# A conditional S5 block on eight cores: two transposes of the unit matrix behind each matmul of the prefix's B product

## The chip, the cores and the metric

The kernel runs on all 8 cores of one Trainium2 chip (two dies of four cores). Every core has its own engines: TensorE (PE, matmuls; PEld is its loading of weights), VectorE (DVE), ScalarE (ACT), GpSimd (POOL) and SyncE (SP, which here issues the transfers). The time is the device time in microseconds of the slowest core. Three runs of the kernel before gave 150.24, 150.43 and 150.45 us; the median is 150.43.

## The reference

Input x has 4 sequences of 1024 tokens and 512 features, with one condition vector t for each sequence. All arithmetic is in float32.

```python
mod = t @ Wm + bm
shift_a, scale_a, gate_a, shift_ff, scale_ff, gate_ff = split(mod, 6)
u = ln(y) * (1 + scale_a) + shift_a              # ln over the 512 features
# S5: a diagonal complex recurrence with 128 states
Lam_bar = exp((Lam_re + 1j * Lam_im) * exp(log_step))
Bu = u @ (((Lam_bar - 1) / Lam)[:, None] * (B_re + 1j * B_im)).T
xs = scan over the tokens: xs[l] = Lam_bar * xs[l-1] + Bu[l]
a_y = 2 * real(xs @ (C_re + 1j * C_im).T) + D_diag * u
y = y + gate_a * a_y
scale_c, shift_c = split(t @ Wc + bc, 2)
y_mod = (ln(y) * (1 + scale_c) + shift_c) * (1 + scale_ff) + shift_ff
out = y + gate_ff * (gelu(y_mod @ W1 + b1) @ W2 + b2)    # 2048 hidden units
```

## The kernel before, in words

Two cores share a sequence and each owns 512 tokens, 4 tiles of 128. The recurrence runs over all tokens of a sequence, so a core also needs the state in which the 512 tokens ahead of its own leave it. Each core works that out alone, from a second input called the prefix (the first half of its sequence, in reverse order; its weight is zero on a first core). There is no traffic between cores. This prefix goes through layer norm, scaling by A1 (the modulation 1 + scale_a) and the product with B; VectorE then weighs the result with a table of powers and sums it over the tokens, which gives the state.

The order on every engine is written out by hand; an engine runs its list from top to bottom and waits on semaphores. On PE the list begins with 56 transposes of the unit matrix (line 618, `BEFORE_DATA`), which need only the table `small`. Then come the transposes of the prefix (lines 545 and 631, 16 of them into banks 4 to 7), in between the product of the condition with A1's weights (line 582) and its transposes into columns (line 590), and then the stage that is changed, the prefix's B product:

```python
            def pre_b_products(k):
                for c in range(2):
                    pe.wait_ge(pre_u_ready, max(k, c) + 1)
                    last = nc.tensor.matmul(bank[PRE_B[c]][:], b_raw[:, k, c], pre_u[:, k],
                                            start=(k == 0), stop=(k == KD - 1))
                    if k == KD - 1:
                        last.then_inc(pre_b_done, 1)
```

It is called for k from 0 to 3 (line 635): for each chunk of 128 features one matmul with the real part of B (c = 0, into bank 4) and one with the imaginary part (bank 5), 512 tokens wide, in float32. The four inputs `pre_u` come from ScalarE (line 854), which scales the turned prefix out of the banks.

Behind the stage on PE stand, in this order: the rows of modulation S1 (line 572), the transposes of the core's own normalized tokens, two tiles that VectorE normalizes and two that ScalarE normalizes (line 641), between them the S1 rows turned into columns (line 596) as soon as ScalarE has copied them (line 864), the rows of the gate (line 572 again), the B product of the own tokens (line 562), the transposes of C (line 663), the skip products (line 673), the C products (line 678) as soon as VectorE has the states, the modulations of the feed-forward part (line 606), the transposes of y (line 685), and from about 52 us on the feed-forward products, where each value is split in a high and a low part and a product is three matmuls (lines 720, 721, 729 for W1 and 536 to 538 for W2). The second half of the own tokens' recurrence runs on VectorE beside that.

ScalarE normalizes two own tiles (line 861) after the statistics of x that VectorE makes (lines 1120 to 1128), then copies the S1 rows. VectorE adds the S1 columns (line 1081), then weighs the prefix's product in banks 4 and 5 (lines 1160 to 1164). SyncE has issued the first loads at once, in one queue; behind the A1 rows, the S1 rows and the gate rows it issues the loads of W1 and W2 (lines 377 to 384).

Bank 0, `bank[A1_BANKS[0][0]]`, holds half of the A1 rows until ScalarE has copied them (line 843), and later the own tokens' transposes (line 641). `unit` is the 128x128 unit matrix in `small`, and `tile(n)` is the columns from 128 n to 128 n + 127.

Of the kernel before, what the change touches and what calls it, by code (L numbers as in the profile page):

```python
# [102 lines left out]
def build(nc, gate_row, x_in, prefix_in, cond_in, cond_row_in, small_in, mod_in, rows_in, b_in, c_in, w1_in, w2_in, out):  # L103
    with ExitStack() as ctx:
# [69 lines left out]
        bank = [ctx.enter_context(nc.psum_tensor(f"bank{m}", [P, TOK], F32)) for m in range(8)]  # L174
# [57 lines left out]
        def tile(i):  # L232
            return slice(i * P, (i + 1) * P)
# [40 lines left out]
        OWN_B, PRE_B = ((0, 1), (2, 3)), (4, 5)  # L274
        C_BANK = 6
        BEFORE_DATA = 56
        A1_BANKS, S1_BANKS, GATE_BANKS = ((0, 1), (2, 3)), (6, 7), (6, 7)
        PRE_ON_VECTOR, X_ON_VECTOR, X_ON_SCALAR = range(HTILES, TILES), range(HTILES), range(HTILES, TILES)
        FF_ROW_BANK, FF_COL_BANK = 0, 1
# [254 lines left out]
        def _(pe):  # L534
# [5 lines left out]
            unit = small[:, SM_UNIT:SM_UNIT + P]  # L540
# [7 lines left out]
# [5 lines that stand above are left out]
                                            start=(k == 0), stop=(k == KD - 1))  # L553
                    if k == KD - 1:
                        last.then_inc(pre_b_done, 1)

            def own_b_product(h, c, ks=range(KD)):

                extra = 1 if h == 0 else 0
                for k in ks:  # L560
                    pe.wait_ge(u1_ready, h * KD + max(k, 1) + 1)
                    last = nc.tensor.matmul(bank[OWN_B[h][c]][:, 0:HTOK + extra], b_raw[:, k, c], u1_half(k, h, extra),  # L562
                                            start=(k == 0), stop=(k == KD - 1))
                    if k == KD - 1:
                        last.then_inc(b_done, 1)
# [51 lines left out]
            pe.wait_ge(small_loaded, 16)  # L617
            for n in range(BEFORE_DATA):
                nc.tensor.transpose(bank[A1_BANKS[0][1]][:, tile(n % KD)], unit, unit)  # L619
# [14 lines left out]
            for k in range(KD):  # L634
                pre_b_products(k)
# [800 lines left out]
```

## Time and profile before

| | |
|---|---|
| median of three runs | 150.43 us (150.24 to 150.45) |
| span of the profiled execution, slowest core | 164.4 us (the cores: 163.5 to 164.4) |
| mean granted clock of its cores | 0.831 to 0.836 |
| PE busy | 155.3 us, 94% |
| DVE, ACT, POOL busy | 92.7, 71.2, 42.9 us |

The profile is of one execution, a single run of its own, and the page gives its span (from the first to the last instruction of a core) and no other time for it. That span is longer than the runs' median, so times of stages below are those of the profiled execution and not of the timed ones. The granted clock is a share of TensorE's full speed. A float32 matmul shows as two records, a transpose as one. The duration of a matmul record is modelled and includes its latency, so the pace of PE is read from the distance of starts, not from durations.

### The profile page before, as it was taken

Reading aid. Unit: us, or ns where it says so; the run is one execution under the profiler, and the core shown is the slowest. Engines: PE = TensorE matmul, PEld = TensorE weight load, DVE = VectorE, ACT = ScalarE, POOL = GpSimd, SP = SyncE. Lnnn points to the kernel's source line nnn. Section 1 sums busy time; section 2 is a strip of 40 time slices with the busy share of each in tenths; the row PEclk is TensorE's granted clock in tenths of the full one; section 3 lists DMA queues with packets and bytes.
Section 4 is the critical chain, followed back from the end, with each engine's and each line's share of the span. In section 5 each row is a group of like instructions: output and inputs, shape, how many; then the busy total and the mean of one; then the engine's idle time right before and its main releaser. Section 6 shows DMA issues by size and latency. Waiting matters only on the chain.

```text
span 164.4 us, 2321 instructions; the slowest of 8 cores (163.5 to 164.4 us)
## 1 busy us (share of the span) xinstructions
PE 155.3 (94%) x824; PEld 126.4 (77%) x824; DVE 92.7 (56%) x266; ACT 71.2 (43%) x154; POOL 42.9 (26%) x73
## 2 busy tenths in 40 slices
PE   2988999999999999999999999999999999999990
PEld 2976436687328998976999998898899899899970
DVE  2878995889577689996496276332131111442053
ACT  3385437887116774560546492432123222222210
POOL 2360854000600865333144330000000094000011
PEclk9999988888888888888888888888888888888888
DMA  7899999999999922970500000000000400021003
GB/s 120 235 305 309 364 327 339 330 296 338 336 327 353 291 60 68 319 191 4 124 0 4 0 0 0 0 0 4 0 0 1 64 4 0 0 92 37 0 0 128
DMA packets 6539, 22.07 MB, mean 134 GB/s; under 512 B 768, under 2 KB 2560, under 8 KB 4736
## 3 DMA queue, kind: packets, MB, share of 16 engines
q1 hardware_dynamic: 6384, 21.80, 43.5%
q8 instruction: 6, 0.10, 0.2%
q10 hardware_dynamic: 144, 0.13, 0.2%
q14 instruction: 5, 0.04, 0.1%
HBM read 20.87 MB, written 1.05 MB: 133 GB/s over the span
## 4 chain that ended last, share of the span: by engine, by line
PE 89%; DMA 4%; DVE 3%; SPq 1%; ACT 1%; issue 1%; ACTq 0%
PE bank L720 11%; PE bank L729 10%; PE bank L721 10%; PE bank L536 10%; PE bank L537 10%; PE bank L538 10%; PE bank L678 5%; PE bank L562 5%; PE bank L552 5%; DMA prefix<-h_prefix 4%; PE bank L606 3%; PE bank L572 1%; PE bank L641 1%; PE bank L685 1%; PE bank L673 1%; PE bank L545 1%
## 5 line engine op out<-in xcount | busy, mean ns | idle before, releaser
L969 DVE TENSOR_TENSOR h_lo<-bank,h_hi 128x256 fp32r<-128x256 f32 (+1 forms) x29 | 12.8, 442 | 51.6 <-ACT h_hi L799 51.6
L720 PE MATMUL bank<-u_hi,w_hi 128*128 128x256 f32 (+1 forms) x120 | 35.2, 320 | 0.3 <-ACT u_hi L805 0.3
L439 POOL TENSOR_TENSOR w_lo<-w_raw,w_hi 128x512 fp32r<-128x512 f32 x16 | 22.5, 1410 | 45.9 <-ACT w_hi L799 35.4
L721 PE MATMUL bank<-u_hi,w_lo 128*128 128x256 f32 (+1 forms) x120 | 34.3, 312 | 0.0
L720 PEld LDWEIGHTS bank<-u_hi,w_hi 128*128 128x128 f32 x120 | 26.3, 219 | 2.5 <-issue 1.0
L721 PEld LDWEIGHTS bank<-u_hi,w_lo 128*128 128x128 f32 x120 | 26.3, 219 | 1.6 <-issue 0.3
L537 PE MATMUL bank<-w_lo,h_hi 128*128 128x512 f32 x62 | 26.9, 434 | 0.0
L536 PE MATMUL bank<-w_hi,h_hi 128*128 128x512 f32 x62 | 26.9, 434 | 0.0
L799 ACT ACTIVATE h_hi<-bank 128x256 fp32r<-128x256 f32 (+1 forms) x29 | 11.6, 400 | 35.3 <-PE bank L538 35.2
L538 PE MATMUL bank<-w_hi,h_lo 128*128 128x512 f32 x62 | 26.8, 432 | 0.0
L933 ACT ACTIVATE bank<-bank,small 128x256 f32<-128x256 f32 (+1 forms) x30 | 13.9, 462 | 26.0 <-PE bank L729 25.2
L729 PE MATMUL bank<-u_lo,w_hi 128*128 128x256 f32 (+1 forms) x120 | 22.0, 313 | 0.0
L729 PEld LDWEIGHTS bank<-u_lo,w_hi 128*128 128x128 f32 x120 | 19.0, 220 | 0.4
L799 ACT ACTIVATE w_hi<-w_raw 128x512 fp32r<-128x512 f32 x32 | 18.6, 624 | 0.5 <-DMA w_raw<-h_w 0.5
L538 PEld LDWEIGHTS bank<-w_hi,h_lo 128*128 128x128 f32 x62 | 13.6, 219 | 2.8
L536 PEld LDWEIGHTS bank<-w_hi,h_hi 128*128 128x128 f32 x62 | 13.6, 220 | 1.6
L537 PEld LDWEIGHTS bank<-w_lo,h_hi 128*128 128x128 f32 x62 | 13.5, 218 | 1.6
L969 DVE TENSOR_TENSOR w_lo<-w_raw,w_hi 128x512 fp32r<-128x512 f32 x16 | 11.5, 718 | 0.8
L619 PE MATMUL bank<-small 128*128 128x128 f32 x56 | 8.7, 333 | 2.9 <-DMA small<-h_small 2.9
L619 PEld LDWEIGHTS bank<-small 128*128 128x128 f32 x56 | 8.4, 177 | 2.9 <-DMA small<-h_small 2.9
L433 POOL TENSOR_TENSOR row_b<-ff_row,row_b 128x512 f32<-128x512 f32 x1 | 1.3, 1283 | 35.1 <-DMA ff_row<-ff_gate_row 35.1
L562 PE MATMUL bank<-u,b_raw 128*128 128x257 f32 (+1 forms) x32 | 9.5, 444 | 0.0
(171 smaller groups left out, 194.4 us busy)
## 6 DMA issues: line engine op xcount, KB each, us to landing
mod_w<-h_mod SPq DMA_DIRECT2D x7, 1024.0 KB, 18.5
w_raw<-h_w SPq DMA_DIRECT2D x7, 1024.0 KB, 19.9
prefix<-h_prefix SPq DMA_DIRECT2D x4, 256.0 KB, 4.6
x<-h_x SPq DMA_DIRECT2D x4, 256.0 KB, 10.5
w_raw<-h_w SPq DMA_DIRECT2D x1, 768.0 KB, 21.7
b_raw<-h_b SPq DMA_DIRECT2D x1, 512.0 KB, 9.9
c_nat<-h_c SPq DMA_DIRECT2D x1, 512.0 KB, 16.4
b_raw<-h_mod SPq DMA_DIRECT2D x1, 512.0 KB, 9.1
```

The costliest lines, as they stand in the source:

```text
L439: return nc.gpsimd.tensor_tensor(o, a, b, ALU.subtract)
L536: nc.tensor.matmul(dst, w_hi, v_hi, start=first, stop=False)
L537: nc.tensor.matmul(dst, w_hi, v_lo, start=False, stop=False)
L538: return nc.tensor.matmul(dst, w_lo, v_hi, start=False, stop=last)
L562: last = nc.tensor.matmul(bank[OWN_B[h][c]][:, 0:HTOK + extra], b_raw[:, k, c], u1_half(k, h, extra), start=(k == 0), stop=(k == KD - 1))
L619: nc.tensor.transpose(bank[A1_BANKS[0][1]][:, tile(n % KD)], unit, unit)
L720: nc.tensor.matmul(hidden(step), w1_hi[g][:, k, part], u_hi[:, k, tokens(step)], start=(j == 0), stop=False)
L721: nc.tensor.matmul(hidden(step), w1_lo[g][:, k, part], u_hi[:, k, tokens(step)], start=False, stop=False)
L729: last = nc.tensor.matmul(hidden(step), w1_hi[g][:, k, part], u_lo[:, k, tokens(step)], start=False, stop=(j == KD - 1))
L799: return nc.scalar.activation(o, a, ACT.Copy)
L933: nc.scalar.activation(hidden(step), hidden(step), ACT.Gelu_apprx_tanh, bias=small[:, SM_B1 + f:SM_B1 + f + 1]).then_inc(gelu_done, 1)
L969: return nc.vector.tensor_tensor(o, a, b, op)
```

## The change

A constant `BETWEEN = 2`, and behind each matmul of the prefix's B product as many transposes of the unit matrix, into columns 0 to 255 of bank 0. Nobody reads what they write.

```diff
         BEFORE_DATA = 56
+        BETWEEN = 2
         A1_BANKS, S1_BANKS, GATE_BANKS = ((0, 1), (2, 3)), (6, 7), (6, 7)
...
                     if k == KD - 1:
                         last.then_inc(pre_b_done, 1)
+                    for n in range(BETWEEN):
+                        nc.tensor.transpose(bank[A1_BANKS[0][0]][:, tile(n)], unit, unit)
```

## Rows read from the trace of the kernel before

**Rows 1.** The page: span, busy time, and the granted clock in 40 slices.
```profile
span 164.4 us, 2321 instructions; the slowest of 8 cores (163.5 to 164.4 us)
PE 155.3 (94%) x824; PEld 126.4 (77%) x824; DVE 92.7 (56%) x266; ACT 71.2 (43%) x154; POOL 42.9 (26%) x73
PEclk9999988888888888888888888888888888888888
```
**Rows 2.** The list of the cores: span and mean granted clock.
```profile
core 4: 164.4 us, clock 0.836
...
die 0 (median of its cores): 163.7 us, clock 0.835
die 1 (median of its cores): 163.9 us, clock 0.835
```
**Rows 3.** The chain of waits: start, us on the chain, what.
```profile
12.57 1.06 PE bank L545 x8
...
15.23 0.22 PE bank L590 x2
15.45 0.45 PE bank L631 x4
...
16.80 7.78 PE bank L552 x16
24.57 1.19 PE bank L572 x8
...
26.97 0.53 PE bank L596 x4
...
29.74 2.33 PE bank L562 x8
...
39.96 4.20 PE bank L678 x8
44.16 4.34 PE bank L606 x32
...
159.88 0.28 PE bank L538
160.18 0.77 DVE x L969 x2
```
**Rows 4.** All waits of PE: for whom, us in total, times, longest.
```profile
PE bank L619 <- DMA small<-h_small: 2.9, 1, 2.9
PE bank L545 <- DVE prefix L984: 1.0, 1, 1.0
PE bank L552 <- ACT pre_u L802: 0.7, 1, 0.7
PE bank L720 <- ACT u_hi L805: 0.3, 1, 0.3
```
**Rows 5.** The timeline of PE's weight loads: start, us, what, idle before.
```profile
18.16 0.19 PEld L552 LDWEIGHTS bank<-pre_u,b_raw 128*128 128x128 f32 x1 [0.24 <-issue]
18.59 0.19 PEld L552 LDWEIGHTS bank<-pre_u,b_raw 128*128 128x128 f32 x1 [0.24 <-issue]
...
22.30 0.22 PEld L552 LDWEIGHTS bank<-pre_u,b_raw 128*128 128x128 f32 x1 [0.31 <-issue]
22.82 0.22 PEld L552 LDWEIGHTS bank<-pre_u,b_raw 128*128 128x128 f32 x1 [0.30 <-issue]
```
**Rows 6.** Windows of L552, then L619: length, PE busy (records), clock, DMA.
```profile
16.80:20.77 3.97, 3.97 (x10) 1.00 1.06 371
20.77:24.57 3.80, 3.80 (x8) 0.81 1.00 326
...
2.90:7.70 4.80, 4.78 (x23) 1.00 1.05 235
7.70:11.60 3.90, 3.88 (x35) 1.00 0.96 301
```
**Rows 7.** The timelines of ACT (two rows) and of DVE (one).
```profile
24.04 1.52 ACT L805 ACTIVATE y<-x,shift_ln,rstd 128x512 f32<-128x512 f32 x2
25.89 0.60 ACT L799 ACTIVATE ff_rows<-bank 128x512 f32<-128x512 f32 x1 [0.33 <-PE bank L572]
...
27.54 0.17 DVE L1081 TENSOR_REDUCE mcol<-bank 128x4 f32<-128x16 f32 x1 [1.71 <-PE bank L596]
```
**Rows 8.** The modulation weights' tile: its issues, and from issue to landing.
```profile
L351 SPq DMA_DIRECT2D mod_w<-h_mod x7: 432/591/7367, 3.5 to 12.5; - x7
...
DMA to landing us min/median/max: 9.0/18.5/27.2
```

## The prediction

> **What bounds the kernel now.** I read the head of the page first. The matrix engine is busy in 94% of a span of 164.4 us, and the row of the granted clock falls from nines to eights in the sixth of forty slices and never comes back [rows 1]. The list of the cores says that this is no mishap of one of them: both dies stand at a mean of 0.835, the core shown at 0.836 [rows 2]. The chain of waits comes next. From 12.57 us, where the last tile of the prefix is normalized and PE takes over, to 160.2 us, where VectorE gates the last tile, nearly every piece is PE's own, end to start [rows 3]. PE's waits then say how much slack it has: 0.7 us ahead of the prefix's B product, 0.3 us ahead of the first hidden tile, and otherwise only the two at the start [rows 4]. So in this execution a microsecond more on PE anywhere behind 16.80 us is a microsecond more at the end, unless one of these waits gets shorter, and the changed place lies behind the longer of them.
>
> The stage itself is line 552: 7.78 us for eight float32 matmuls, sixteen records [rows 3]. Is it PE that limits it, or its waits? The weight loads answer: one starts with each record, 0.43 us apart before 20.77 us (18.16, 18.59) and 0.52 us apart behind it (22.30, 22.82) [rows 5], and the granted clock is 1.00 in the one stretch and 0.81 in the other [rows 6]. The spacing goes with the clock, so the array sets the pace and there is no hole in which an added instruction could lie. (The "issue" behind these rows is idle time of the weight loader, which waits for the matmul to move on; the matmul row itself is busy throughout, 3.97 of 3.97 and 3.80 of 3.80 us.)
>
> **The change, part by part.** It adds two transposes behind each of 4 x 2 matmuls: sixteen instructions, no wait, no signal, no DMA. The target is a bank that ScalarE read last for the A1 rows, well before the stage, and that PE writes next in the transposes of x, in its own order; so nobody new waits for the bank. Nothing is removed and nothing is moved past another queue.
>
> Price of a pair at the upper clock: two transposes of 128x128 stand between others on the chain and take 0.22 us, and four take 0.45 us [rows 3], 0.11 us each. At 0.81 four take 0.53 us, so a pair costs 0.265 us. Eight pairs are 8 x 0.22 = 1.76 us at the upper clock and 8 x 0.265 = 2.12 us at the lower. Their weight loads cost nothing more at those rows, where each transpose also has a load of its own. Bounds: below, zero, if something else were late there anyway. Above, the transposes of the unit matrix ahead of the data, the very instruction that is added: 23 records in 4.80 us at their slowest, 0.21 us each, 35 in 3.90 us later, 0.11 us each [rows 6]; sixteen at 0.21 us are 3.3 us. I take 0.11, since the stage runs long after that slow stretch, at the clock of the other.
>
> In the profiled execution the clock falls 3.97 us into the stage. Pairs behind the fall cost 0.265, and if it falls at the same moment, all the added work is pushed behind it: 1.76 / 0.8125 = 2.17 us. I expect 164.4 + 2.1 = 166.5 us if a profile is taken in the same condition.
>
> **From the profile to the median.** The median is 150.43 us, 14.0 us below the span of the one profiled execution, so it was not timed under these clocks. If the clock had stayed at 1.00 from 20.77 us to the end of PE at 160.2, the span would shorten by 0.1875 x 139.4 = 26.1 us, to 138.3. The timed executions lie between: about half of the loss is gone if nothing lies around the span, all of it if some 12 us do. Either way the early part most likely ran at the upper clock, and then one cover is there that the profile does not show. The product that follows (S1 rows, line 572) is copied by ScalarE at 25.89 us; ScalarE normalizes x until 24.04 + 1.52 = 25.56 and has waited only 0.33 us [rows 7]. That normalizing hangs on VectorE's statistics of x, not on PE. At the upper clock the B product's 3.80 us behind the fall shrink by 0.71 us and the S1 rows' 1.19 us by 0.22 us; the rows would be ready at 24.96, 0.60 us before ScalarE is free. So of 1.76 us the first 0.60 are hidden by ScalarE's normalizing, and 1.16 us remain: ScalarE's copy, then PE's four transposes of line 596, then VectorE, which has already waited 1.71 us for them [rows 7], all move together. If that cover is gone, 1.76 us remain; with the profile's clock, 2.1.
>
> Does anything farther on take in the rest? The modulation weights of line 606 land by 12.5 + 27.2 = 39.7 us [rows 8]. PE reaches that line at 44.16 us here; at the upper clock throughout it would get there at 23.86 + 0.8125 x 19.59 = 39.8, not before the data. VectorE's states in between hang on the S1 columns and so move with the change. The DMA requests that SyncE issues behind the S1 rows slip by as much, but PE waits for no DMA after the first load [rows 4]. So I forecast 150.43 + 1.16 = **151.6 us**; the likeliest case's own range is 151.4 (a little more cover) to 152.6 (the profile's clock, +2.1).
>
> **The rivals.** *The clock stays up longer (faster).* The first dense float32 stage begins at 16.80 us and the clock falls in it. Two light transposes of a matrix that is nearly all zeros, 0.22 us beside 0.86 us, thin it out by a fifth. The price of a fall that comes later is 0.1875 us for each us, so 1.76 us are earned back when it is put off by 9.4 us, to 30.2 us, the beginning of the own B product at 29.74. Put off to the C product at 39.96 us [rows 3] it saves 0.1875 x 19.2 = 3.6 us, net -1.84: 148.6 us. For it: the fall sits in exactly this stage on the core shown. Against it: the stage keeps four fifths of its density, the own B product is of the same kind, and a hundred microseconds of dense products follow. The Trainium skill's page "TensorE: Matmul & The Clock Gate", Part 1, speaks for it: a limiter driven by current takes a whole die to 13/16 once three of its cores run dense matmuls, and it depends on the data, operands of only zeros or ones not tripping it. The trace agrees with the level, 0.81 on both dies [rows 2, 6], but holds no stage that tells whether light work in between defers it. I give it 0.16.
>
> *It is hidden (no change).* If in the timed executions VectorE's and ScalarE's work on x ends 1.2 us later against PE than I put it, all 1.76 us lie beside it: 150.4 us. For it: at a higher clock PE is earlier and the others are not, and the waits of PE in the profile are those of a slow PE. Against it: it needs three times the slack that the rows give. 0.13.
>
> *The clock drops (much slower).* If transposes pull PE down to the lower of its levels, 1.2 GHz, the eight matmuls take 0.86 us more each and the transposes 0.21: 6.9 + 3.3 = 10.2 us, about 160 us. If only the transposes are slow, 153.8 us. Against it: 56 transposes and nothing else ran from 2.9 to 11.6 us, and it was during them that their spacing halved [rows 6], so transposes alone brought the clock from 1.2 to 2.4 GHz. The same page's Part 4 says the opposite, that the fast clock does not engage in transpose mode; by that sentence diluting the stage with them is a risk, and these rows differ from it. 0.05 for both.
>
> **How the numbers follow.** The forecast has 0.64, the clock staying up 0.16, hidden 0.13, the drop 0.05, and 0.02 are for what I did not think of. About 0.2%, 0.3 us, is what a measurement of this kernel tells from no change. Slower by more than that: 0.64 + 0.05 and half of the rest, 0.70. Within it: 0.13. Faster: 0.17, with the other half. The range leaves out most of the faster case and of the drop: 149.9 to 153.0 us.
>
> **What would show it.** Right: in the changed profile line 552's stage grows from 7.78 to about 9.5 to 9.9 us with sixteen new records at 0.11 to 0.13 us, the chain is still PE's throughout, and ScalarE's idle time ahead of the S1 copy grows from 0.33 us. Wrong: a fall of the clock that lies 10 us or more behind 20.77 (the faster rival), records of the B product 0.86 us apart (the drop), or PE waiting behind the S1 rows with the end unmoved (hidden). If the median moves by 2.1 us and not by 1.2, the cover on ScalarE was not there.

## The result, and the profile after

The changed kernel took 151.35 us (151.12 to 151.56, four runs) beside 150.37 us of the kernel before, timed with it: a ratio of 1.0072 (95% interval 1.0056 to 1.0087), 0.84 to 1.31 us more, 0.98 by the medians. Forecast were 151.6 us. The kernel before, however, has two very different times, and which of them it takes goes by the chip or the occasion: 150.4 us here, 165.8 to 167.5 us in every execution on the three chips that the experiments used, where its clock falls as in the profile ahead of the prediction. There the change has another effect altogether, and that is what the experiments are mostly about. On such a chip the changed kernel kept its clock in two executions and lost it on two of the eight cores in two others, and the ratio given for that run is of the two that kept it.

The head of the page of the changed kernel (where the kernel before took 150.4 us), busy time, the clock, and the chain by engine (it could be followed back to 32.99 us only, so its shares do not add up to the span):

```profile
span 149.4 us, 2353 instructions; the slowest of 8 cores (148.6 to 149.4 us)
PE 140.1 (94%) x840; PEld 113.3 (76%) x840; DVE 94.4 (63%) x266; ACT 70.8 (47%) x154; POOL 42.4 (28%) x73
PEclk9999999999999999999999999999999999999998
PE 60%; DVE 13%; ACT 2%; issue 1%; ACTq 0%
```

The clock stays up to the end, where [rows 1] have it fall in the sixth slice. This execution took 151.23 us in all, so 1.8 us lie around its span. The stage on PE's timeline, start, us, what (the distance of two starts is the pace):

```profile
16.48 1.10 PE L553 MATMUL bank<-pre_u,b_raw 128*128 128x512 f32 x2 [0.70 <-ACT pre_u L805]
17.42 0.38 PE L558 MATMUL bank<-small 128*128 128x128 f32 x2
17.64 1.02 PE L553 MATMUL bank<-pre_u,b_raw 128*128 128x512 f32 x2
...
24.97 0.38 PE L558 MATMUL bank<-small 128*128 128x128 f32 x2
25.28 1.06 PE L575 MATMUL bank<-mod_w,cond 128*32 128x512 f32 x8
...
38.63 3.88 PE L681 MATMUL bank<-c_gated,z 128*128 128x512 f32 x8 [0.37 <-DVE z L972]
```

A pair stands in the list for 17.64 - 17.42 = 0.22 us, as the pair of [rows 3] did; the stage is 25.28 - 16.48 = 8.80 us long. What follows it on ScalarE, and then on VectorE:

```profile
23.72 1.53 ACT L808 ACTIVATE y<-x,shift_ln,rstd 128x512 f32<-128x512 f32 x2
26.48 0.60 ACT L802 ACTIVATE ff_rows<-bank 128x512 f32<-128x512 f32 x1 [1.23 <-PE bank L575]
...
27.85 0.17 DVE L1084 TENSOR_REDUCE mcol<-bank 128x4 f32<-128x16 f32 x1 [2.35 <-PE bank L599]
```

These are the lines of [rows 7] after the change. ScalarE is free at 25.25 us and waits 1.23 us for the S1 rows. Had PE come 1.76 us earlier, it would have come 0.53 us before ScalarE was free: so much of the added work is covered, and 1.23 us show. PE's waits, of all [rows 4] lists:

```profile
PE bank L553 <- ACT pre_u L805: 0.7, 1, 0.7
PE bank L546 <- DVE prefix L987: 0.6, 1, 0.6
PE bank L723 <- ACT u_hi L808: 0.4, 1, 0.4
PE bank L681 <- DVE z L972: 0.4, 1, 0.4
```

One is new, 0.4 us at line 681, the first C product, for VectorE's states: at the higher clock PE catches up with VectorE, which has worked almost without a break since the S1 columns came at 27.85 us. So what delays the S1 columns delays PE there.

### The profile page after: what moved, and what is told of

Same layout as the page of the kernel before. It is cut to its first block, busy times and chain, and to the rows that moved or that the text cites. A ratio compares the mean times of both kernels' runs of the same rounds, so it can differ in the third digit from the quotient of the medians.

```text
span 149.4 us, 2353 instructions; the slowest of 8 cores (148.6 to 149.4 us)
## 1 busy us (share of the span) xinstructions
PE 140.1 (94%) x840; PEld 113.3 (76%) x840; DVE 94.4 (63%) x266; ACT 70.8 (47%) x154; POOL 42.4 (28%) x73
## 4 chain that ended last, share of the span: by engine, by line
PE 60%; DVE 13%; ACT 2%; issue 1%; ACTq 0%
PE bank L723 9%; PE bank L724 9%; PE bank L732 9%; PE bank L537 8%; PE bank L538 8%; PE bank L539 8%; DVE z L972 4%; PE bank L681 4%; DVE w_lo L972 3%; PE bank L609 2%; DVE z L1218 2%; DVE x L972 2%; PE bank L688 1%; DVE h_lo L972 1%; ACT h_hi L802 1%
## 5 line engine op out<-in xcount | busy, mean ns | idle before, releaser
L723 PE MATMUL bank<-u_hi,w_hi 128*128 128x256 f32 (+1 forms) x120 | 31.8, 295 | 0.4 <-ACT u_hi L808 0.4
L724 PE MATMUL bank<-u_hi,w_lo 128*128 128x256 f32 (+1 forms) x120 | 31.1, 290 | 0.0
L723 PEld LDWEIGHTS bank<-u_hi,w_hi 128*128 128x128 f32 x120 | 22.8, 190 | 2.6 <-issue 1.0
L537 PE MATMUL bank<-w_hi,h_hi 128*128 128x512 f32 x62 | 24.4, 394 | 0.0
L538 PE MATMUL bank<-w_lo,h_hi 128*128 128x512 f32 x62 | 24.4, 394 | 0.0
L539 PE MATMUL bank<-w_hi,h_lo 128*128 128x512 f32 x62 | 24.1, 389 | 0.0
L724 PEld LDWEIGHTS bank<-u_hi,w_lo 128*128 128x128 f32 x120 | 22.9, 191 | 1.4 <-issue 0.2
L732 PEld LDWEIGHTS bank<-u_lo,w_hi 128*128 128x128 f32 x120 | 16.9, 192 | 0.3
L972 DVE TENSOR_TENSOR w_lo<-w_raw,w_hi 128x512 fp32r<-128x512 f32 x16 | 15.1, 946 | 0.5
L553 PE MATMUL bank<-pre_u,b_raw 128*128 128x512 f32 x16 | 8.3, 598 | 0.7 <-ACT pre_u L805 0.7
```

The source lines that it names most:

```text
L537: nc.tensor.matmul(dst, w_hi, v_hi, start=first, stop=False)
L538: nc.tensor.matmul(dst, w_hi, v_lo, start=False, stop=False)
L539: return nc.tensor.matmul(dst, w_lo, v_hi, start=False, stop=last)
L723: nc.tensor.matmul(hidden(step), w1_hi[g][:, k, part], u_hi[:, k, tokens(step)], start=(j == 0), stop=False)
L724: nc.tensor.matmul(hidden(step), w1_lo[g][:, k, part], u_hi[:, k, tokens(step)], start=False, stop=False)
L732: last = nc.tensor.matmul(hidden(step), w1_hi[g][:, k, part], u_lo[:, k, tokens(step)], start=False, stop=(j == KD - 1))
```

## The experiments

**Is the kernel before different at the clock of the timed runs?** The kernel before, without an edit, profiled again:

```diff
(no line changed)
```

> The kernel before, unchanged, for a profile at the clock of the timed runs. Cover theory: granted clock near 1.00 throughout, span near 148.4 us (149.4 less the 1.0 by which the medians differ), the B product 6.9 us long, and ScalarE not waiting at all ahead of the S1 copy (idle 0, against 1.23 us in the changed kernel): the copy starts about 0.6 to 1.0 us earlier against the start of the B product than in the changed kernel, while the B product ends 1.76 us earlier. Rival (the shortfall arises later, in VectorE's stage from 50 to 70 us): the S1 copy is 1.76 us earlier, and the difference shrinks only behind 50 us. Second rival (a clock that is lower in the kernel before even when timed): mean clock clearly under 0.99.

Here it took 166.32 us (165.97 to 167.10, ten runs), at a mean clock of 0.83 in the profiled one. So the second rival named there is what came, in a way that none of the theories had: the same kernel took 150.4 us on the forecast's occasion. Head of the page, and windows (from and to, length, PE busy, clock, DMA share, GB/s):

```profile
span 164.5 us, 2321 instructions; the slowest of 8 cores (163.1 to 164.5 us)
PEclk9999988888888888888888888888888888888886
20.50:21.00 0.50, 0.50 (x2) 1.00 1.03 328
21.00:21.50 0.50, 0.50 (x2) 0.86 0.93 360
21.50:22.00 0.50, 0.50 (x2) 0.81 1.28 393
```

The page agrees with [rows 1, 6]: the clock falls inside the B product, 4.0 us behind its first matmul (17.08 us on this core) and 3.8 to 4.8 us on the eight cores, and never rises again. A fall from which nothing comes back is what the prediction's 14 us between span and median were. A slack of the kernel before at the full clock could not be read here.

The clocks of the single cores, which are on record for every execution from here on, show more: the two cores that share a sequence (0 and 1, 2 and 3, 4 and 5, 6 and 7) always fall or keep their clock together, and the pairs do so apart from each other. In two of these ten executions one pair kept it, with spans of 148.9 to 150.3 us beside about 164. Of the kernel before's 53 executions on the three chips 198 of 212 pairs fell. The time is that of the slowest core, so one fallen pair is enough for the long time.

**One transpose.**

```diff
-        BETWEEN = 2
+        BETWEEN = 1
```

> One transpose behind each of the eight matmuls instead of two: 0.88 us of added work. Cover theory with a cover of 0.6 to 0.8 us: 0.1 to 0.3 us over the kernel before (150.5 to 150.7 us), and 0.88 us under the changed kernel less what is still hidden. Rival (a fixed share of the added work is taken up somewhere, 0.98 of 1.76): 0.49 us over, 150.9 us.

On the same chip: 166.91 us, ratio 1.0051 (1.0031 to 1.0071). The clock falls in the profiled execution as before, and the eight transposes cost 0.5 to 1.2 us by the interval; at the lower clock they are 8 x 0.13 = 1.06 us. That tells nothing of the cover. For the clock one transpose does something already: of the 32 pairs of its eight executions 20 fell, where 110 of 112 fell in the kernel before on this chip. But at least one pair fell each time. The fall in the profile, on a core whose stage starts at 17.32 us:

```profile
21.00:21.50 0.50, 0.50 (x3) 0.96 1.04 328
21.50:22.00 0.50, 0.50 (x2) 0.81 0.97 303
```

**Four transposes.**

```diff
-        BETWEEN = 2
+        BETWEEN = 4
```

> Four transposes behind each matmul: 3.52 us of added work. Cover theory: the cover is used up by the first 0.6 to 0.8 us, so 2.7 to 2.9 us over the kernel before (153.1 to 153.3 us). Rival (a fixed share): 1.96 us over, 152.3 us.

Beside 166.31 us of the kernel before: 153.46 us (153.20 to 155.52), ratio 0.9251 (0.9213 to 0.9289). The 153.1 to 153.3 us of the cover theory came out nearly, but the question was another one now: with 32 useless transposes the kernel is 7.5% faster there, since the clock does not fall to 0.81 on any core.

```profile
PEclk9996899999999999999999999999999999999999
12.91 1.94 PE L546 MATMUL bank<-small,prefix 128*128 128x128 f32 x8 [2.20 <-DVE prefix L987]
30.46 0.60 ACT L802 ACTIVATE ff_rows<-bank 128x512 f32<-128x512 f32 x1 [2.98 <-PE bank L575]
```

The dip in the clock's row is another matter: on this core PE had waited 2.20 us for the normalized prefix, and its next eight transposes started at half pace, eight in 1.94 us where [rows 3] have 1.06, the lower of the two levels. That execution took 155.36 us; another took 155.52, and the other four 153.2 to 153.6.

**The same sixteen, elsewhere.**

```diff
                 w2_products(step - LAG)
+                if step == 20:
+                    for n in range(16):
+                        nc.tensor.transpose(bank[2][:, tile(n % 2)], unit, unit)
```

> The same sixteen transposes of the unit matrix, in one block and in the middle of the feed-forward products (behind the W2 products of step 20, into a bank that is free by then), none in the B product. Cover theory: nothing covers PE there, so the whole 1.76 us shows, 152.1 us. Rival (transposes cost less than 0.11 us each wherever they stand, or the end takes up a fixed share): about 1.0 us, 151.4 us.

168.19 us, ratio 1.0125 (1.0107 to 1.0142), so 1.8 to 2.4 us more than 166.31, with the clock fallen all the same. At 0.81 sixteen are 16 x 0.13 = 2.1 us, as their starts show (128.3 to 130.3 us for the first fifteen distances):

```profile
L772 PE MATMUL bank<-small x16: 301/306/306, 128.3 to 130.3; 128*128 128x128 f32 x16
```

Where PE alone sets the pace, the whole price shows. Transposes that come long after the fall do not lift the clock again.

**The change itself, on such a chip.**

```diff
(the changed kernel, no further edit)
```

> The changed kernel again, beside the kernel before, on whichever chip this is. Dilution theory (the B product at full density is what makes the clock fall, and light transposes in between prevent it; whether the clock falls at full density differs from chip to chip): where the kernel before takes 166 us at 0.83, this one keeps 1.00 and takes 151 to 152 us; where before takes 150.4 us, 151.4. Rival (two are not enough, it takes four): where before takes 166 us, this one takes about 168 us at 0.83. Rival (the chip's condition of the moment sets the clock and the kernel has no part in it): both kernels show the same clock.

On a second chip, where the kernel before takes 166.34 us: 151.74 and 152.24 us in two executions, 168.15 and 168.62 us in two others. The ratio, of the first two alone, is 0.9138 (0.9112 to 0.9164). In each of the two others cores 0 and 1 fell, to 0.83 to 0.84 in the mean, and the other six kept 0.99 or more: 2 of 16 pairs, where 61 of 68 fell in the kernel before on this chip. So neither the dilution theory nor its rival is right as it stood: two transposes behind each matmul prevent most of the falls, not all. The profiled execution is one of those that kept the clock:

```profile
span 149.9 us, 2353 instructions; the slowest of 8 cores (149.4 to 149.9 us)
PEclk9999999999999999999999999999999999999999
```

The two others lie 1.8 and 2.3 us over the kernel before, about the 2.1 us that the prediction gave for the fallen clock. They left no trace beside the spans and clocks of their cores.

**In one block.**

```diff
             for k in range(KD):
                 pre_b_products(k)
+            for n in range(32):
+                nc.tensor.transpose(bank[A1_BANKS[0][0]][:, tile(n % 2)], unit, unit)
```

> Thirty-two transposes of the unit matrix in one block behind the B product, as many as four behind each matmul, but none in between. Dilution theory: the B product is as dense as before, so where the kernel before falls to 0.81 this one falls at the same place, 20 to 21 us, and takes 166.3 + 32 x 0.13 less a cover of some tenths, about 170 us; on a chip where before does not fall, 153.2 us. Rival (any light work or later start of what follows prevents the fall): clock 1.00 and about 153.3 us.

170.80 us, ratio 1.0290 (1.0242 to 1.0338), the clock as in the kernel before, on all eight cores each time:

```profile
PEclk9999988888888888888888888888888888888886
```

As many transposes as in the run with four, all behind the stage, and the fall is there. It comes 3.8 to 4.3 us behind the stage's first matmul, ahead of all of them, so they can't have a part in it.

**Other data.**

```diff
-                        nc.tensor.transpose(bank[A1_BANKS[0][0]][:, tile(n)], unit, unit)
+                        nc.tensor.transpose(bank[A1_BANKS[0][0]][:, tile(n)], prefix[:, 0, tile(n)], unit)
```

(with `BETWEEN = 4`)

> Four transposes behind each matmul as in the run that kept the clock, but of a tile of the normalized prefix instead of the unit matrix (the result of these transposes is read by nobody). If it is the pauses in the float32 products that count: clock 1.00, about 153.4 us. If it is the near-zero data of the unit matrix that count: the clock falls as in the kernel before, about 170 us where before takes 166.

153.74 us, ratio 0.9237 (0.9213 to 0.9261), the clock kept on all cores. So it does not take the unit matrix in both operands: the first is now a normalized tile. The second is the unit matrix still, as a transpose needs it, so what two dense operands would do is not shown. ScalarE's wait is that of the run with four:

```profile
28.87 0.60 ACT L802 ACTIVATE ff_rows<-bank 128x512 f32<-128x512 f32 x1 [2.97 <-PE bank L575]
```

**Three transposes.**

```diff
-        BETWEEN = 2
+        BETWEEN = 3
```

> Three transposes behind each matmul. Dilution theory: clock 1.00; 8 x 0.11 = 0.88 us over the changed kernel, 152.3 us, and 0.88 us below the one with four. If the threshold lies between two and four this one may fall: about 168.5 us.

153.01 us in the mean of two executions (152.68, 153.34), ratio 0.9200 (0.9166 to 0.9234): kept in both, on all cores.

```profile
28.82 0.60 ACT L802 ACTIVATE ff_rows<-bank 128x512 f32<-128x512 f32 x1 [2.10 <-PE bank L575]
```

**Which part of the stage?** Three kernels on a third chip, beside 166.19 us of the kernel before. First, three transposes behind the first four matmuls alone:

```diff
-        BETWEEN = 2
+        BETWEEN = 3
...
-                    for n in range(BETWEEN):
+                    for n in range(BETWEEN if k < 2 else 0):
```

> Three transposes behind each of the first four matmuls of the B product and none behind the last four: twelve, 1.32 us. Theory A (the clock falls after about 4 us of unbroken dense float32 products; breaking the run is enough): the unbroken rest is 3.4 us, so clock 1.00 where the kernel before falls, ScalarE idle about 0.8 us ahead of the S1 copy, and a time 0.44 us under the changed kernel's kept executions, about 151.3 us. Theory B (the share of light work over the whole stage counts): twelve are fewer than the sixteen that only hold half of the time, so it falls in most executions, about 167.5 us. On a chip where before takes 150.4 us, about 151.2.

151.65 us (151.51 to 152.84, four runs), ratio 0.9140 (0.9082 to 0.9197). It kept the clock in all four, with fewer transposes than the change has, which speaks against a share over the whole stage. The last four matmuls run without a break, from 21.85 us:

```profile
PEclk9999999999999999999999999999999999999998
17.02 1.10 PE L553 MATMUL bank<-pre_u,b_raw 128*128 128x512 f32 x2 [0.70 <-ACT pre_u L805]
17.95 0.49 PE L558 MATMUL bank<-small 128*128 128x128 f32 x3
...
21.85 3.60 PE L553 MATMUL bank<-pre_u,b_raw 128*128 128x512 f32 x8
```

Second, the same behind the last four alone:

```diff
-                    for n in range(BETWEEN):
+                    for n in range(BETWEEN if k >= 2 else 0):
```

(with `BETWEEN = 3`)

> Three transposes behind each of the last four matmuls and none behind the first four. Theory A: the first four matmuls are 3.4 us without a break, short of the 3.9 us at which the clock fell, so clock 1.00 and about 151.3 us; Theory B: as the kernel with them in the first half, a fall in most executions, 167.5 us. A third theory, that the fall is set off by the stage's first 2 us and only comes 4 us later: this one falls at 20 to 21 us and the one with the first half thinned does not.

167.64 us (167.61 to 167.79, three executions), each 1.4 to 1.6 us over the kernel before, about the price of twelve transposes at the lower clock (12 x 0.13); 10 of 12 pairs fell. The theory of the whole stage's share falls with this run and the last one: the same twelve keep the clock in the first half and do not in the second. The theory of a run's length is not tried by it, as the expectation had one matmul too few: the first transposes come behind the fifth, and the run ahead of them is 4.4 us long and not 3.4. The third theory's forecast came. On the core shown the stage begins at 16.70 us, the first transposes come at 21.07, and the clock falls in the window that begins with them:

```profile
16.70 4.53 PE L553 MATMUL bank<-pre_u,b_raw 128*128 128x512 f32 x10 [0.69 <-ACT pre_u L805]
21.07 0.54 PE L558 MATMUL bank<-small 128*128 128x128 f32 x3
...
21.00:21.50 0.50, 0.50 (x5) 0.89 0.96 360
```

The first row is ten records, five matmuls without a break. Third, eight in one block behind the fourth matmul:

```diff
-                    for n in range(BETWEEN):
-                        nc.tensor.transpose(bank[A1_BANKS[0][0]][:, tile(n)], unit, unit)
+                    for n in range(8 if (k, c) == (1, 1) else 0):
+                        nc.tensor.transpose(bank[A1_BANKS[0][0]][:, tile(n % 2)], unit, unit)
```

> Eight transposes in one block behind the fourth matmul, none elsewhere: 0.88 us, of which 0.5 us are covered, so 0.35 us over a kernel before that keeps its clock. Theory A (unbroken run): two runs of 3.4 us with 0.9 us between, clock 1.00, 150.7 us. Theory B (share of light work): as few as one behind each matmul, which fell in every execution, so it falls, 167 us.

167.31 us, ratio 1.0067 (1.0045 to 1.0089): fallen, in 19 of 20 pairs. The stage starts at 17.20 us, PE runs only transposes from 20.70 to 21.58, and the fall comes at the end of them, about 21.5 us by the second window's mean of 0.82. So it came behind a run of 3.5 us, which the theory of a run's length held to be too short:

```profile
17.20 3.67 PE L553 MATMUL bank<-pre_u,b_raw 128*128 128x512 f32 x8 [0.70 <-ACT pre_u L805]
20.70 1.05 PE L558 MATMUL bank<-small 128*128 128x128 f32 x8
21.58 4.38 PE L553 MATMUL bank<-pre_u,b_raw 128*128 128x512 f32 x8
...
21.00:21.50 0.50, 0.50 (x7) 1.00 1.02 328
21.50:22.00 0.50, 0.50 (x4) 0.82 0.80 303
```

**Eight, at the very beginning.** As many as in the last, four behind each of the first two matmuls:

```diff
-        BETWEEN = 2
+        BETWEEN = 4
...
-                    for n in range(BETWEEN):
+                    for n in range(BETWEEN if k < 1 else 0):
```

> Four transposes behind each of the first two matmuls of the B product, none elsewhere: eight, as many as in the block in the middle that fell. Theory (what sets off the fall is how dense the first 2 to 3 us of the stage are, and it comes 4 us after the stage's start): clock 1.00 where the kernel before falls, and 0.88 us of which 0.5 are covered, 150.7 us, the fastest of all. Rival (six dense matmuls behind the thinned part are enough to set it off later): the clock falls, at about 22 us instead of 20 to 21, and the time is 167 us; if the thinned part only shifts it, it falls in a part of the executions, as with two behind each.

151.24 us (150.83 to 152.21, six executions) beside 166.13 us, ratio 0.9111 (0.9067 to 0.9155), the clock kept in all six. It is the second chip again, where the change itself kept it in two of four.

```profile
PEclk9999999999999999999999999999999999999998
16.98 1.10 PE L553 MATMUL bank<-pre_u,b_raw 128*128 128x512 f32 x2 [0.69 <-ACT pre_u L805]
17.91 0.60 PE L558 MATMUL bank<-small 128*128 128x128 f32 x4
...
19.65 5.32 PE L553 MATMUL bank<-pre_u,b_raw 128*128 128x512 f32 x12
...
26.09 0.60 ACT L802 ACTIVATE ff_rows<-bank 128x512 f32<-128x512 f32 x1 [0.34 <-PE bank L575]
```

Six matmuls without a break, from 19.65 us on, 5.2 us, do not bring the clock down, nor do the dense stages behind them. Eight transposes behind the first two are enough, and the same eight behind the fourth matmul are not. So on these chips the way in which the stage begins decides about the fall. How much of its beginning counts stays open: the change too has eight transposes in the stage's first 4.4 us (those behind the first four matmuls), and lost 2 of 16 pairs on this chip where this kernel lost none of 24, too few to tell the two apart. This one has the lowest ratio of those run on a chip where the clock falls, though its interval overlaps that of the kernel with three behind the first four; where the kernel before takes 150.4 us it was not tried.

## Why the prediction was right, and where it was not

**Price of the added work: right.** 0.22 us a pair at the upper clock, 8 pairs, 1.76 us; the trace has 0.22. Where nothing covers them sixteen cost 1.8 to 2.4 us at the lower clock, forecast 2.1.

**The cover on ScalarE: right, a little smaller.** Forecast were 0.60 us hidden and 1.16 left. The waits ahead of the S1 copy, in kernels that kept the clock, are 0.34 us with 8 transposes, 0.77 with 12, 1.23 with 16, 2.10 with 24 and 2.98 with 32: 0.11 us for each, and zero at about 5 transposes, that is 0.53 us of cover and 1.23 us left, inside the measured 0.84 to 1.31. PE meets the same delay at line 681, where it waits 0.4 us for VectorE in each of these kernels: from the stage's first matmul to that line's it is 21.27 us with 8, 22.15 with 16 and 23.91 with 32. No trace of the kernel before with its clock up is at hand, so the 0.53 us is a line drawn through the others. The spans of cores with a clock above 0.99 are a rougher check: on the second chip their median is 148.8 us in the kernel before (10 cores), 148.9 with 8 transposes, 149.7 with 16 and 151.2 with 32, so of the change's 1.76 us 0.9 show.

**The upper clock in the timed executions: right, but its reckoning was not.** That the timed kernel kept its clock was read from its median, without a row of it; on the second chip of the experiments the same edit cost 2 us or saved 14, so it is luck that the change was timed where the clock stays up anyway. The span of 138.3 us that I gave the kernel before for a clock of 1.00 throughout was wrong. The changed kernel runs at 1.00 throughout, spans 149.4 us, and 1.8 us lie around it. The step that failed is the term 0.1875 x 139.4 = 26.1 us: the feed-forward products do not shorten by the clock's ratio, 0.8125. The chain of waits has these pieces, of the kernel before with its clock fallen (the first experiment) and then of the changed kernel:

```profile
123.41 0.53 PE bank L729 x4
...
124.21 0.26 PE bank L537
```

```profile
123.67 0.48 PE bank L732 x4
124.15 0.23 PE bank L537
```

The same four products with the low part of the input take 0.53 us at the lower clock and 0.48 at the upper, one of W2's 0.26 and 0.23: ratios of 0.91 and 0.88, not 0.81. The float32 matmuls and the transposes of the first stages do follow the clock (0.43 us at the upper and 0.52 at the lower, 0.22 and 0.265). With these ratios, as an estimate, the 29 us from 20.77 to 50 us shorten by 0.1875 x 29 = 5.4 us, and the 110 us behind them by 9 to 12%, 10 to 13 us: together 15 to 19 us. Measured, a fall of the clock costs 166.2 - 150.4 = 16 us and not 26.

**The stage's length: missed** by the condition it assumed. I wrote 9.5 to 9.9 us; it is 8.80, because the clock did not fall in it.

**"The chain is still PE's throughout": missed.** PE has 60% of the chain, VectorE 13%, and PE waits 0.4 us for VectorE's states at line 681 of the changed kernel.

**The rival that I gave 0.16 is what the change can do where the clock falls**, and I had its size wrong too. It was priced as a fall put off to the C product, 148.6 us, taken off a median that had no fall in it to put off. What the runs show is that it does not fall at all, 14 us, in two of the change's four executions there and in all 22 of the five kernels with three or four transposes behind at least the first two matmuls of the stage. The sign that I had named for this rival, a fall 10 us later or more, stands in the changed profile (no fall) though the time is that of the forecast: the profile that it was set against was of the other condition. The argument against it was that the own B product is of the same kind and a hundred microseconds of dense products follow. In every execution that kept its clock they follow too, and none lowers it. That the profile ahead of the prediction and the timed runs were of two conditions was seen, and the sum was made for one of them; that the change could decide between the two was left at the rival's price.

**The Trainium skill's rules.** "TensorE: Matmul & The Clock Gate", Part 1, names a limiter at 13/16 of the clock that depends on the data. The level agrees, 0.81. That it takes a whole die at once, as the prediction has it from the Trainium skill's page, these runs contradict: pairs of cores fell, in two executions of the change cores 0 and 1 alone. That the data of the transposes matter, which I took from it for this rival, these runs do not show: with a normalized tile as the first operand the clock is kept as with the unit matrix in both. The sentence in Part 4 of the same page of the Trainium skill, by which transposes leave the fast clock unengaged, would have meant about 160 us; no kernel with transposes in the stage took that, and the sixteen of the change start 0.11 us apart.

**What stays open.** Why the kernel before kept its clock on the forecast's occasion and lost it on the three chips of the experiments; no run tells whether that is the chip or its condition of the moment. Why two cores fall together: they are neighbours and have the same sequence. How much of the stage's beginning counts. And whether it is current, as that page of the Trainium skill has it: no run measures that.

## What to carry to other kernels

Before an edit is priced, compare the span of the profile with the timed median: a span of 164.4 us beside a median of 150.4 said here that the profile was of a clock that the timed runs did not have, and the same edit costs 1 us in one condition and can save 14 in the other. On a kernel whose clock falls and never rises again, look at what PE does just ahead of the fall: eight transposes behind the first two float32 matmuls of the first dense stage, 0.88 us of work, kept the clock for the whole kernel, where eight behind the fourth matmul and thirty-two behind the stage did not. Try added work in one place at a time: here twelve transposes kept the clock in one half of the stage and lost it in the other. And read the clock of every core, as one fallen pair sets the time of all eight.

## What the runs showed of the hardware that was not expected

- The fall to 0.81 comes 3.8 to 5.2 us behind the first float32 matmul of the stage, on every core of the seven profiles that have it, once while PE had run only transposes for 0.8 us.
- It goes by pairs of cores, 0 and 1, 2 and 3, 4 and 5, 6 and 7, and by degrees: 110 of 112 pairs fell in the kernel before on the first chip and 20 of 32 with one transpose behind each matmul; 61 of 68 and 2 of 16 with none and two on the second; none of 88 in the five kernels with three or four behind the first two matmuls or more.
- The time of the eight cores leaps all the same: 165.8 us or more if a single pair falls, 150.8 to 155.5 us if none does.
- With the clock up, products of the split values take 0.23 us for 512 columns and not the 0.21 us that 0.26 x 0.81 would be: these take 9 to 12% less time at a clock at which others take 19% less.
- After 2.20 us without work PE ran its next eight transposes at half pace, 1.2 GHz, in 1.94 us instead of 1.06; in the kernel with the prefix's data it had waited 2.47 us there, and the level did not fall.
